# 320 one-row transfers on the sync queue beside the expert loop

## The diff under test

A DRAM scratch of four rows and four semaphores are added. After the load of w2 the sync queue waits for g_idx, then issues 320 transfers of one row of 512 bytes from the SBUF tile ident to a row of the scratch. The transfer n waits until the transfer n - 4 has landed. Behind them the queue waits for the last four, and goes on with the waits for the scatters as before. No other engine's program is touched, and nothing reads the scratch.

```diff
+SMALL = 320
...
+        small_dram = nc.dram_tensor("small_dram", (4, P), F32).ap()
...
+        S.update({f"small{n}": ctx.enter_context(nc.semaphore(f"small{n}")) for n in range(4)})
...
             sp.wait_ge(S["b_cross"], 2 * PAIRS)
             sp.dma_start(w2s, io["w2"]).then_inc(S["w2_in"], 16)
 
+            sp.wait_ge(S["g_idx"], 1)
+            for n in range(SMALL):
+                wait_done(sp, S[f"small{n % 4}"], 16 * (n // 4))
+                sp.dma_start(small_dram[n % 4:n % 4 + 1], ident[0:1, :]).then_inc(S[f"small{n % 4}"], 16)
+            for n in range(4):
+                sp.wait_ge(S[f"small{n}"], 16 * (SMALL // 4))
 
             for b in range(BUFS):
                 sp.wait_ge(S[f"y_out{b}"], 16 * len(range(b, RUN_TILES, BUFS)))
```

## What the kernel has to compute

```python
gate_logits = xf @ gate_w.T
weights, indices = jax.lax.top_k(gate_logits, TOP_K)
weights = jax.nn.softmax(weights, axis=-1)
combine = jnp.zeros((N, E)).at[jnp.arange(N)[:, None], indices].add(weights)
out = jnp.zeros_like(xf)
for e in range(E):
    h = jax.nn.silu(xf @ w1[e].T) * (xf @ w3[e].T)
    y = h @ w2[e].T
    out = out + combine[:, e:e + 1] * y
```

## Where the time went without the edit

| what | before |
|---|---|
| device time, median of 3 (range) | 497.84 us (497.08 to 499.4) |
| the profiled execution: its time, its span | 494.98 us, 493.2 us |
| PE, DVE, ACT, POOL busy, share of the span | 77%, 46%, 33%, 47% |
| mean granted TensorE clock | 0.882 |
| DMA moved, mean rate | 34.53 MB, 70 GB/s |
| DMA packets: all, under 512 bytes | 16102, 4500 |

### Its profile

One profiled execution on the slowest core, in us unless ns is written; L12 is line 12 of the kernel. 1 busy time (PEld: TensorE's weight loads), 2 busy tenths in 40 slices (PEclk: granted clock), 3 DMA queues, 4 the chain that ended last, 5 costly groups with the idle time before them and its releaser, 6 DMA issues.

```text
span 493.2 us, 7170 instructions
## 1 busy us (share of the span) xinstructions
PE 380.1 (77%) x2272; PEld 316.4 (64%) x2272; DVE 228.6 (46%) x559; ACT 162.6 (33%) x326; POOL 233.2 (47%) x255
## 2 busy tenths in 40 slices
PE   1999998852999998699477877887887887888800
PEld 1666653831688877556367777786886886887800
DVE  3565645140599999449613322222233333334327
ACT  2445434020223222353023333333333333234336
POOL 4464434220866664100370666666666666664620
PEclk9999999795999999779577899889889889889965
DMA  8920000018313223620020111111111111112159
GB/s 249 238 56 2 0 0 1 5 33 112 91 37 92 64 64 127 258 87 0 16 55 5 44 43 45 43 44 44 43 45 42 40 44 44 44 40 38 38 185 347
DMA packets 16102, 34.53 MB, mean 70 GB/s; under 512 B 4500, under 2 KB 5544, under 8 KB 15528
## 3 DMA queue, kind: packets, MB, share of 16 engines
q1 hardware_dynamic: 10792, 24.68, 17.7%
q0 software_dynamic: 4544, 9.32, 6.6%
q10 hardware_dynamic: 736, 0.13, 0.1%
HBM read 20.77 MB, written 9.11 MB: 61 GB/s over the span
## 4 chain that ended last, share of the span: by engine, by line
PE 52%; another core or an unknown queue 16%; issue 11%; DVE 6%; ACT 5%; DMA 5%; POOL 3%; SPq 1%; ACTq 0%; DVEq 0%; POOLq 0%
PE psum L1015 7%; PE psum L805 7%; PE psum L999 6%; PE psum L990 4%; PE psum L893 4%; PE psum L786 3%; PE psum L794 2%; PE psum L954 2%; PE psum L843 2%; PE psum L869 2%; ACT s_all L742 2%; PE psum L918 2%; DVE xn L1057 2%; DMA rwc<-in_rwc 2%
## 5 line engine op out<-in xcount | busy, mean ns | idle before, releaser
L587 POOL DMA_INDIRECT y_dram<-shared,idx_scatter x71 | 70.0, 986 | 70.1 <-DVE xgt_hl L1312 51.0
L582 POOL DMA_INDIRECT shared<-tn_dram,idx_gather x71 | 69.0, 972 | 59.9 <-DVE idx_gather L1307 38.6
L1325 DVE COPY shared<-psum 128x256 f32<-128x256 f32 (+1 forms) x36 | 15.1, 421 | 102.1 <-remote 62.2
L1015 PE MATMUL psum<-RS,xgt_hl 128*128 x142 | 54.8, 386 | 7.9 <-DVE xn L1318 5.2
L1015 PE MATMUL psum<-w_hi,xgt_hl 128*128 x142 | 50.6, 356 | 0.0
L736 ACT ACTIVATE shared<-psum 128x384 f32<-128x384 f32 x71 | 33.2, 492 | 50.3 <-PE psum L1015 24.1
L1057 DVE TENSOR_SCALAR xn<-T,mv,rstd 128x128 f32<-128x128 f32 (+1 forms) x64 | 41.9, 748 | 5.4 <-POOL rstd L495 5.4
L990 PE MATMUL psum<-ident,shared 128*128 128x128 f32 x108 | 18.8, 321 | 33.2 <-ACT xgt_hl L731 33.0
L1318 DVE TENSOR_TENSOR shared<-shared,psum 128x384 f32<-128x384 f32 x36 | 19.9, 554 | 43.8 <-issue 30.6
L1015 PE MATMUL psum<-w_lo,xgt_hl 128*128 x142 | 38.8, 356 | 0.0
L990 PEld LDWEIGHTS psum<-ident,shared 128*128 128x128 f32 x108 | 14.3, 163 | 38.2 <-issue 37.7
(11 more groups left out here) (182 smaller groups left out, 758.0 us busy)
## 6 DMA issues: line engine op xcount, KB each, us to landing
star<-y_dram SPq DMA_DIRECT2D x16, 256.0 KB, 5.1
star<-in_w SPq DMA_DIRECT2D x2, 1536.0 KB, 8.4
rw<-spec SPq DMA_DIRECT2D x8, 256.0 KB, 3.8
turned_b<-spec SPq DMA_DIRECT2D x8, 256.0 KB, 3.8
tn_dram<-xn SPq DMA_DIRECT2D x8, 256.0 KB, 2.1
out<-T SPq DMA_DIRECT2D x8, 256.0 KB, 4.0
spec<-in_w SPq DMA_DIRECT2D x1, 1536.0 KB, 6.5
shared<-in_sp_even SPq DMA_DIRECT2D x1, 1280.0 KB, 14.0
```

Of the source, the lines that this page charges most:

```text
L582: pool.indirect_dma_start(xg[j % BUFS], None, tn_dram, bass.IndirectOffsetOnAxis(ap=idx_gather[:, j:j + 1], axis=0)).then_inc(S[f"g_x{j % ...
L587: pool.indirect_dma_start(y_dram, bass.IndirectOffsetOnAxis(ap=idx_scatter[:, j:j + 1], axis=0), yo[:, j % BUFS * P:j % BUFS * P + P], Non ...
L1015: mm = pe.matmul(h[:, 0:HID], xgt[j // 2 % 2][xs][:, j % 2 * P:j % 2 * P + P], w_hl[ws][:, cols], start=(n == 0), stop=(n == 2))
```

## Measured

The kernel now needs 1.0% more time.

The kernel with the 320 transfers takes 505.24 us (median of 5 runs, 502.12 to 506.38) against 497.84 us before (5 runs, 496.58 to 502.79). The ratio on record is 1.0103, with a 95% interval of 1.0056 to 1.0150: slower by about 1%. The profiled execution took 502.12 us, its span is 500.4 us against 493.2 us.

What follows compares the result with a forecast made beforehand. The prediction took the loop as unchanged and the last scatter, then the loads of y, as setting the end; 176 us of transfers fit into 232.6 us free on the sync queue, adding 0 us: 498.0 us, range 496.2 to 501.5 us.

Steps and rivals of the forecast that it cites:

- Only one sequencer gets work, and no other engine's program changes: Sync queue between g_idx and the last scatter: only SyncE gets added work, which adds 0 us to the sum.
- Inside the loop the engines could only feel the transfers through the gathers and scatters: Expert loop: gathers and scatters were the only path for a slowdown; a microsecond more on a gather costs nothing.
- The DMA side costs nothing: DMA engines in the expert loop: 0.16 MB added while they are 13% busy and the loop moves about 40 GB/s.
- The queue has 0.73 us for each transfer and needs 0.5 to 0.6: Sync queue: 232.6 us free for 320 transfers that need 176 us, ending some 56 us before it is needed.
- the forecast 417 us: Sync queue: predicted end of the 320 transfers, at about 0.55 us each.
- the 0.35 us taken as the least: Sync queue: issuing a small transfer occupies it for 0.35 to 0.58 us.
- the 2 us of the large stores that served as the bound: Landing of a transfer: no longer than the 1.9 and 2.1 us medians of 128 KB and 256 KB stores to DRAM.
- TensorE is busy for 15.7 of 20 us and no DMA is among its waits: Expert loop: support for the claim that the engines could feel the transfers only through gathers and scatters.
- The strongest way to a slower end: Sync queue: 3.3 us a round, 264 us for 80 rounds, loads of y 31 us late, kernel about 529 us.

## Review

### Why the prediction was wrong

The forecast was 498.0 us with a range of 496.2 to 501.5 us; the kernel took 505.24 us, above the range. It slowed by 1%, where no change was forecast.

The main cause: the expert loop slows while the sync engine executes instructions, be they transfers, counts on semaphores or bare additions and branches. From the first to the last copy of a hidden tile it took 214.2 us with the transfers and 203.8 us without. That is 10.4 us, of which 7.4 us reached the end in the profiled execution because its loop began 3.0 us earlier, by a difference that arose ahead of the new block. With the transfers taken out and only 700 register additions and branches left on the sync engine, the loop still took 213.9 us and the kernel 1.0177 times the kernel before (1.0092 to 1.0262).

Point by point:

- **Only one sequencer gets work, and no other engine's program changes.** True, but not enough. The failing step was "Inside the loop the engines could only feel the transfers through the gathers and scatters." They felt them another way, which the prediction put at nothing and which cost 10.4 us of loop: the sequencers have something else in common. In the stretches where they all falter, sync instructions that otherwise take 17 ns (counts) or 33 ns (additions) took up to 727 ns in the kernels that have these in place of the transfers. In one step of the kernel with the transfers ScalarE got TensorE's count 5 us after the matmuls' records, and TensorE then idled for 4.18 us. Such gaps are in the kernel before as well (3.76 us in one step); with the sync engine's instructions they are longer and more frequent: ScalarE stood idle for 2.9 us or more between two of its instructions 9 times in the loop before and 16 times after.
- **The DMA side costs nothing.** Right for the bytes and for the load of the DMA engines. The DMA share of the whole loop was 0.14 with and without the one-row transfers. Sixteen times the bytes gave a ratio of 1.0189 (1.0134 to 1.0243), which a cost by the byte would have put far higher, and with no transfer, only the counts, the ratio was already 1.0115 (1.0047 to 1.0183). Yet a transfer cost 28 to 48 ns of loop and a bare instruction 14 to 16 ns; where that difference comes from stays open.
- **The queue has 0.73 us for each transfer and needs 0.5 to 0.6.** The conclusion was right, the size too careful: it needed 0.37 us and was done at 354.5 us instead of the forecast 417 us. A single row occupied the queue for 0.25 us, less than the 0.35 us taken as the least, and landed sooner than the 2 us of the large stores that served as the bound.
- **TensorE is busy for 15.7 of 20 us and no DMA is among its waits, so it is safe.** The step took presence of slack on the DMAs for slack of the loop. A loop step of 6.3 us (the prediction took it for about 6) is a chain of handshakes between TensorE, ScalarE and VectorE, and whatever delays the counts delays it. The list of waits showed it before the change: ScalarE and VectorE together waited 137 us (62.2 + 41.6 + 18.4 + 14.7) for "remote", the profile's word for a count whose sender it can't name; on a single core no other core can be meant. The prediction left that out.
- **The strongest way to a slower end: the queue reaches the loads of y late.** It did not happen here; with 800 empty turns instead of the transfers it did, the turns ending at 526.4 us and ScalarE idle for 46.63 us.

The clock goes along with it but isn't the root. The loop from the first to the last hidden copy in three kernels: before, with the 320 one-row transfers, and with 320 transfers of 16 rows (length, then busy time of PE, its weight loads, DVE, ACT, POOL; granted clock, DMA share, GB/s):

```profile
261.70:465.50 203.80, 167.98 (x1080) 160.93 (x1080) 63.40 (x135) 70.27 (x136) 120.59 (x123) 0.90 0.14 40
```

```profile
258.70:472.90 214.20, 172.32 (x1080) 164.13 (x1080) 63.62 (x136) 69.88 (x136) 120.67 (x123) 0.87 0.14 39
```

```profile
261.80:479.10 217.30, 170.84 (x1080) 162.35 (x1080) 63.84 (x136) 69.59 (x136) 121.02 (x123) 0.90 0.19 49
```

The same 1,080 matmuls kept TensorE busy for 4.3 us longer with the one-row transfers, at a granted clock of 0.87 instead of 0.90; the other 6.1 of the 10.4 us are added idle time. With 16-row transfers the clock stayed at 0.90, and 10.6 of 13.5 us are added idle time. So the waits come first, and the clock adds to them where it falls.

What stays open is what the sequencers share. It needs no added DMA, no added count on a semaphore and no added fetching of instructions by DMA, since 800 empty turns of register additions and branches slowed the loop by 20.6 us with every DMA queue's packet count at the old number. One candidate, argued and not shown, is the recording of the trace itself: each of these instructions leaves a record, a transfer leaves more than one, and the cost went with their number, 14 to 16 ns for a bare instruction and 28 to 48 ns for a transfer. If it is the recording, packets weigh little in it: the 16-row transfers brought 9,599 more recorded packets than the one-row transfers and cost 3.1 us more of loop. The Trainium skill's page "NOTIFIC — the notification-queue block", section 7.1 on overflow, says that the block's internal pipeline always pushes back on the producers rather than lose a record inside. By that rule an engine would stall when that pipeline is full, and the 0.71 us from one transfer to the next in the gaps agree with such a stall, without proving it. The recording as a whole does lose records: of the 71 counts that VectorE adds behind the gate products, the traces before and after hold about 50 each; where they are lost no run shows. Every timed execution listed here carries a recorded span and clock, so no run shows the loop unrecorded; whether it would lose anything then was not tried.

### What to carry to other kernels

That its queue has room and its data path is empty doesn't make work on an idle engine free, at least in executions recorded as these were. Where a loop lives on short handshakes between engines, count the instructions that an idle sequencer would execute meanwhile, and try the change with empty instructions in place of the transfers: if the loop slows just as much, the moved bytes are innocent, and one transfer of many rows is the cheaper form (16 rows a transfer cost 13.5 us of loop, one row 10.4 us). And a profile that puts large idle times down to a releaser it can't name may be telling that counts arrive late, as the records here showed; look there before calling a stage bound by its busiest engine.

### What the runs showed of the hardware that was not expected

- The loop loses about 14 to 16 ns for each register, branch or semaphore instruction of the sync engine, and 28 to 48 ns for each small transfer. More of them cost more, 10.4 us of loop for 320 transfers and 18.0 us for 640, though unevenly: with 640, six steps took from 36.9 to 46.1 us.
- The faltering comes in stretches. In the kernel with the 320 transfers they lie about 21 us apart and last about 7 us. In them many transfers were issued 0.71 us apart, otherwise 0.3 us (15 and 23 issues in two windows of 7 us).
- A store of one 512-byte row from SBUF to DRAM has a short round trip. With four in flight and 0.3 us between the issues, a transfer had landed within 1.2 us of its issue. The section on the anatomy of a DMA in the Trainium skill's page "DMA: Bandwidth & Descriptors" gives a fixed cost of about 2.0 us per DMA on the GpSimd path; for this store on the sync queue the trace shows less, and the trace decides.
